# Keeping the residual of a local-attention stack turned on the chip: channels on partitions, the token shift as a column offset

## The chip, the cores and the metric

One Trainium2 chip, all 8 cores, each core running the same program on its own 2 of the 16 sequences, with no exchange between cores. The metric is the device time in microseconds (us) of the slowest core. All matrix work is in float32.

## The reference, cut to what matters

Four blocks follow one another on x (16 sequences, 128 tokens, 128 channels), each added to x through a tanh gate: a cross-attention with top-k and a state-space convolution, a mixture of 8 experts, a second cross-attention of 16 heads, and then the block that the change is about, a stack of 6 layers:

```
def shift_tokens(t):
    a, s = jnp.split(t, 2, -1)
    s = jnp.pad(s, ((0, 0), (1, 0), (0, 0)))[:, :-1]
    return jnp.concatenate([a, s], -1)
...
def ffn_layer(x, g, bln, W1, b1, W2, b2):
    mu = x.mean(-1, keepdims=True)
    var = ((x - mu) ** 2).mean(-1, keepdims=True)
    xn = (x - mu) / jnp.sqrt(var + 1e-05) * g + bln
    hg = xn @ W1 + b1
    a, gate = jnp.split(hg, 2, -1)
    return a * jax.nn.gelu(gate, approximate=False) @ W2 + b2
for i in range(DEPTH):
    x = attn_layer(shift_tokens(x), Wqkv[i], q_scale[i], k_scale[i], Wo[i]) + x
    x = ffn_layer(shift_tokens(x), ln_g[i], ln_b[i], W1[i], b1[i], W2[i], b2[i]) + x
return x
```

`attn_layer` makes q, k and v for 16 heads of 64, divides q and k by their norms, rotates them, takes a softmax over a band of 32 tokens back, and projects the result. `shift_tokens` moves the upper 64 channels of every token one token later.

## The kernel before, in words

The program is written by hand for every engine: SP issues all DMAs, and PE, ACT, DVE and POOL each run a fixed list of steps, joined by semaphores (`done[...]` counts the units that have finished a step). Nothing reorders a list: a step that waits holds everything behind it on its engine.

Up to about 150 us a core runs the first three blocks for its two sequences (steps `x0_*`, `f0_*`, `route_*`, `expert_*`, `x1_*`). The setup of the state-space kernel (DVE `row_cosines`, `wave_powers`, `rows_summed`; POOL `wave_turned`, `row_sines`) runs in between from the start. The cross-attention of sequence 1 (`x1_*(1)`) ends with `x1_out(1)` (L2065) and the normalisation `x1_next_in` / `x1_next_centre`, which writes XD, the residual that the stack starts from. While that runs, the lists already hold the front half of the stack's first unit: PE has `rows_of(0, ...)` ahead of `x1_probs_turned(1, ...)` (L1201 to L1206).

The stack is 12 units, n = 2 * layer + sequence. A unit has a front half: `rows_of` (L1025: q and k, four 128-column products for each half of the heads), `squared` on ACT (L1284), `multiplied` on DVE (L1597: the rotation's products), `turned` on POOL (L634: their sums), `squares_summed` (L1045), the inverse norms on DVE (`norms_inverted`, L1608), `values`, `key_norms_spread`, `keys_normed` and `scores` (L982). It has a back half: `maxima` on DVE, `exps` on ACT (L1292, four groups of four heads), `sums_inverted` on DVE, `probs` on POOL (L641), `probs_turned` on PE, `outputs` (L1077), `projected` (L1091), `attended` on DVE (L1687: adds the residual), the normalisation, `gate_up` and `linear_up` (L967, L975), the GELU, `gated` and `down`. One pass of the loop runs the back half of one unit beside the front half of the next, so the two sequences alternate; the front half of a unit needs the output of the unit two before it.

Before, the residual XD has tokens on partitions. The shift is a product with a shifted identity (`shifted`, L1098); the normalisation is `moments_out` on DVE (L1694: bn_stats, bn_aggr, + eps), `root_of_variance` on POOL (L653), `normed` on DVE, `normed_turned` on PE (L1114, a transpose) and `normed_out` on DVE (L1648, scale and bias by channel). The sum x + attention + b2 (`attended_kept` on POOL, L646) goes two ways. `next_residual` (L1104) turns and shifts it into the bank xT, `down_turned` (L1009) adds the second feed-forward product, turned and shifted, onto it, and ACT copies the bank to xsT (`x_out_turned`, L1277), from which the next unit's q, k and v are made:

```
pe.matmul(bank["xT"][0:64], weight(n, W_2 + D * c, 64), mT[:, c, 1:T + 1], start=False, stop=(c == FC - 1), skip_group_check=True)
ins = pe.matmul(bank["xT"][64:128], weight(n, W_2 + D * c + 64, 64), mT[:, c, 0:T], start=False, stop=(c == FC - 1), skip_group_check=True)
```

`down` (L1018) makes the same product once more with tokens on partitions, and `x_out` on DVE (L1675) adds it to XD. After the last unit, one DVE instruction (L2238) adds XD for both sequences to X, and one DMA stores X. SP loads the next layer's 2.6 MB of weights (L511 to L514) when the layer two before is done.

## Time and profile before

| | us |
|---|---|
| median of 3 runs | 474.62 (473.65 to 475.89) |
| the profiled execution, its own time | 475.43 |
| its span, first to last instruction, slowest core | 473.5 |
| busy: PE / PEld / DVE / ACT / POOL | 360.0 / 290.0 / 294.6 / 276.6 / 182.1 |
| DMA | 25.53 MB, 54 GB/s on average |

The profile is that of the slowest core (cores 467.9 to 473.5 us). PE is TensorE's products, PEld its weight loads, which overlap them. A product of float32 shows as two instructions. Every row of a timeline is: start, duration, engine, line, operation, output <- inputs, shape, how many were merged, and in brackets how long the engine was idle before it and who released it. The granted clock is given in tenths or as a share of TensorE's full speed of 2.4 GHz.

### The profile page before, as it was taken

What the parts mean: (1) busy time and instruction counts of PE and PEld (TensorE: products, weight loads), DVE (VectorE), ACT (ScalarE), POOL (GpSimd) and SP (SyncE); (2) the same over time, 40 slices, a digit from 0 to 9 for tenths busy, and PEclk for the clock granted to TensorE, in tenths of its full rate; (3) what the DMA queues carried; (4) which work ended last, traced back from release to release, by engine and by line L of the source; (5) the groups of instructions that cost most, each with busy time, mean ns of one, the idle gap of its engine ahead of it and who ended that gap; (6) DMA issues with size and microseconds to landing.
All of it is one profiled execution on the core that took longest, in us unless ns stands there. A gap on an engine that the chain in (4) does not pass through costs nothing.

```text
span 473.5 us, 10304 instructions; the slowest of 8 cores (467.9 to 473.5 us)
## 1 busy us (share of the span) xinstructions
PE 360.0 (76%) x3692; PEld 290.0 (61%) x3704; DVE 294.6 (62%) x792; ACT 276.6 (58%) x809; POOL 182.1 (38%) x191
## 2 busy tenths in 40 slices
PE   0161934698987869889897979797989898888584
PEld 0021823398874658667676767676767677676473
DVE  0879676535365766575757576767676667676502
ACT  4942100266563348494949595858585867767652
POOL 0128101314342725463636354454534252515220
PEclk9999999999898798999999999999999999999955
DMA  6995000000006000000600041003200230000000
GB/s 125 291 325 214 5 1 0 0 1 3 2 0 228 0 2 1 2 1 1 226 6 1 1 171 61 1 1 112 119 1 1 70 161 1 0 2 3 0 1 11
DMA packets 4165, 25.53 MB, mean 54 GB/s; under 512 B 939, under 2 KB 2196, under 8 KB 3092
## 3 DMA queue, kind: packets, MB, share of 16 engines
q1 hardware_dynamic: 4116, 24.88, 15.6%
q8 instruction: 30, 0.49, 0.4%
q14 instruction: 19, 0.16, 0.1%
HBM read 24.75 MB, written 0.13 MB: 53 GB/s over the span
## 4 chain that ended last, share of the span: by engine, by line
PE 42%; issue 22%; POOL 14%; DVE 12%; ACT 6%; DMA 2%; SPq 1%; POOLq 0%; DVEq 0%; ACTq 0%
PE pA L997 5%; ACT arena L1297 4%; PE pD L1095 4%; PE pC L1043 4%; POOL arena L644 4%; PE pD L1088 4%; DVE arena L1606 4%; POOL arena L639 3%; PE pD L972 2%; PE pC L1052 2%; PE pD L890 2%; PE pC L1061 2%; PE pD L979 2%; PE pB L900 2%; DVE mx L1669 2%
## 5 line engine op out<-in xcount | busy, mean ns | idle before, releaser
L644 POOL TENSOR_TENSOR arena<-arena,rsum 128x512 f32<-128x512 f32 x48 | 49.5, 1039 | 83.8 <-DVE rsum L1685 83.5
L639 POOL TENSOR_TENSOR arena<-arena 128x512 f32<-128x512 f32 x48 | 60.9, 1270 | 25.5 <-DVE arena L1606 25.5
L1036 PE MATMUL pC<-xsT,WL 128*128 128x128 f32 x384 | 52.9, 287 | 17.8 <-DVE arena L1606 13.0
L1036 PEld LDWEIGHTS pC<-xsT,WL 128*128 128x128 f32 x384 | 46.7, 195 | 24.4 <-issue 20.8
L1606 DVE TENSOR_TENSOR arena<-pC,tables 128x1024 f32<-128x1024 f32 x48 | 56.6, 1219 | 5.8 <-ACT arena L1290 5.8
L1297 ACT ACTIVATE arena<-pA,nm,rq 128x128 f32<-128x128 f32 x96 | 43.0, 474 | 2.4 <-DVE nm L1673 2.4
L1297 ACT ACTIVATE arena<-pB,nm,rq 128x128 f32<-128x128 f32 x96 | 43.4, 493 | 0.0
L1669 DVE TENSOR_REDUCE mx<-pA 128x4 f32<-128x512 f32 x24 | 16.5, 688 | 23.9 <-PE pB L997 23.9
L1259 ACT COPY arena<-pC 128x512 f32<-128x512 f32 x24 | 14.7, 611 | 23.8 <-PE pC L1043 23.8
L1271 ACT ACTIVATE gate<-pD,LC 128x128 f32<-128x128 f32 x36 | 10.6, 365 | 30.6 <-PE pD L972 30.6
L1290 ACT ACTIVATE arena<-pC 128x512 f32<-128x512 f32 x48 | 26.8, 620 | 2.7 <-PE pC L1036 2.7
L997 PEld LDWEIGHTS pA<-arena 32*128 32x128 f32 x384 | 22.4, 186 | 5.1 <-issue 5.1
L1095 PE MATMUL pD<-WL,arena 128*128 128x128 f32 x192 | 25.4, 287 | 0.0
L1088 PE MATMUL pD<-arena 128*64 128x128 f32 x384 | 25.3, 288 | 0.0
L1043 PE MATMUL pC<-WL,xsT 128*128 128x512 f32 x48 | 25.3, 608 | 0.0
L651 POOL TENSOR_TENSOR x_attended_b<-x_attended,B 128x128 f32<-128x128 f32 x12 | 5.5, 454 | 51.3 <-DVE x_attended L1692 51.3
L997 PE MATMUL pA<-arena 32*128 32x128 f32 x384 | 24.6, 276 | 0.0
L997 PE MATMUL pB<-arena 32*128 32x128 f32 x384 | 24.6, 276 | 0.0
L1095 PEld LDWEIGHTS pD<-WL,arena 128*128 128x128 f32 x192 | 23.1, 197 | 2.2 <-ACT arena L1311 1.9
L1452 ACT ACTIVATE arena<-pD,CO 128x128 f32<-128x128 f32 x64 | 18.1, 368 | 10.7 <-PE pD L890 6.2
L1074 PE MATMUL pB<-ident_sb,arena 128*128 128x128 f32 x96 | 17.1, 304 | 9.3 <-POOL arena L644 9.3
L1088 PEld LDWEIGHTS pD<-arena 128*64 128x64 f32 x384 | 22.3, 144 | 2.2 <-issue 2.2
(323 smaller groups left out, 931.9 us busy)
## 6 DMA issues: line engine op xcount, KB each, us to landing
WL<-w_l SPq DMA_DIRECT2D x6, 2624.0 KB, 11.4
arena<-mw SPq DMA_DIRECT2D x1, 2048.0 KB, 17.9
WL<-mw SPq DMA_DIRECT2D x1, 2048.0 KB, 23.7
W<-w SPq DMA_DIRECT2D x1, 972.0 KB
R<-r SPq DMA_DIRECT2D x1, 840.0 KB, 11.8
W<-w SPq DMA_DIRECT2D x1, 568.0 KB, 13.3
rope_sb<-rope SPq DMA_DIRECT2D x1, 384.0 KB
B<-l_b SPq DMA_DIRECT2D x1, 384.0 KB
```

The lines of the kernel that those rows point to most:

```text
L639: pool.tensor_tensor(r[:, 4 * x + 1 + half, :], r[:, 4 * x + 1 + half, :], r[:, 4 * x + 3 * (1 - half), :], ALU.add).then_inc(done[f"{name ...
L644: pool.tensor_tensor(prob[:, 4 * g:4 * g + 4, :], prob[:, 4 * g:4 * g + 4, :], rsum[:, in_group(g)].unsqueeze(2).to_broadcast([T, 4, T]), ...
L997: ins = pe.matmul(group(g)[:, 128 * c:128 * c + 128], r[at, 1 + half, c, :], r[at, 5 + half, c, :], start=False, stop=(c == 3 and half == ...
L1036: ins = pe.matmul(bank[name][:, 128 * c:128 * c + 128], weight(n, W_QKV + x * INNER + 512 * half + 128 * c, 128), xsT[:], start=True, stop ...
L1043: pe.matmul(bank[f"v{j}"], xsT[:], weight(n, W_QKV + 2 * INNER + 512 * j, 512), start=True, stop=True).then_inc(done[f"v{j}"], 1)
L1088: ins = pe.matmul(bank[f"O{j}"][o:o + E, at:at + T], v[:, n % 2, E * h:E * h + E], probT[:, h, :], start=True, stop=True)
L1095: ins = pe.matmul(bank["y"], oT[:, c, :], weight(n, W_O + D * c, D), start=(c == 0), stop=(c == 7))
L1290: act.activation(sq[:, 2 * x + half, :], bank[name[0] + name[1]], ACT.Square).then_inc(done[name[0] + "sq" + name[1]], 1)
L1297: ins = act.activation(prob[:, h, :], group(g)[:, 128 * (h % 4):128 * (h % 4) + 128], ACT.Exp, bias=nm[:, h:h + 1], scale=rq[:, n % 2, h:h ...
L1452: ins = act.activation(gT[e % 2][:, c, :], pD[:, e % 2, 128 * c:128 * c + 128], ACT.Gelu, bias=co("mb1", 4 * e + c))
L1606: dve.tensor_tensor(out_, src, tab, ALU.mult).then_inc(done[f"{name}m{b}"], 1)
L1669: dve.tensor_reduce(mx[:, in_group(g)], chunks(group(g)), AX.X, ALU.max).then_inc(dve_own.sem, dve_own.step("done"))
```

## The change

The residual lives in R, channels on partitions, 129 columns for each sequence: the lower 64 channels use columns 0 to 127, the upper 64 columns 1 to 128, so that reading columns 0 to 127 gives the shifted tokens. `projected` and `down` write this form directly, in halves of 64 channels. `shifted`, `next_residual`, `normed_turned`, `down_turned` and the copy to xsT in every unit go. The normalisation is three products (`centred`, `variance`, `root_spread`) with two ACT steps between. `rows_of` and `values` read R; they wait for `x_out` of the unit two before. At the end R is turned back (two products for each sequence, step PF), X is added and stored for each sequence by itself. All four lists are in a new order: in the loop every engine now starts with the front half's `rows_of` / `squared` / `multiplied` / `turned` mixed with the softmax of the unit before, and the stack's first unit stands behind the whole of `x1_*(1)`. In the earlier blocks some steps change places. The diff, cut:

```
@@ tensors
+        R = sb("residual", [D, B, T + 1])
+        centre_of = sb("centre_sb", [128, 128])
-        xa = sb("x_attended", [T, D])
+        xa = sb("x_attended", [D, T + 1])
...
@@ SP
             for l in range(2, DEPTH):
-                sp.wait_ge(done["z"], (l - 2) * B + B)
-                sp.wait_ge(done["zT"], (l - 2) * B + 2 * B)
+                sp.wait_ge(done["zT"], (l - 2) * B + B)
...
-            for g in range(NG):
-                sp.wait_ge(VF.sem, VF.at("x", g))
+            for b in range(B):
+                sp.wait_ge(VF.sem, VF.at("x", b))
+                sp.dma_start(out.rearrange("b t d -> t b d")[:, b, :], X[:, b, :]).then_inc(s_out, 16)
...
@@ POOL
+            context_spread(0)
+            layer_tables(0, 0)
+            layer_tables(0, 1)
             f0_out_root(1)
...
+                if 0 <= late < UNITS:
+                    probs(late, 1)
+                    probs(late, 3)
+                    probs(late, 0)
+                if old < UNITS:
+                    turned(old, 0, 0)
+                if 0 <= late < UNITS:
+                    probs(late, 2)
+                if old < UNITS:
+                    turned(old, 0, 1)
+                if 0 <= late < UNITS:
+                    attended_kept(late)
+                if old < UNITS:
+                    turned(old, 1, 0)
+                if 0 <= late < UNITS:
+                    root_of_variance(late)
+                if old < UNITS:
+                    turned(old, 1, 1)
...
@@ PE
             def down(n):
                 pe.wait_ge(done["gate"], FC * (n + 1))
                 for c in range(FC):
-                    ins = pe.matmul(bank["z"], mT[:, c, 1:T + 1], weight(n, W_2 + D * c, D), start=(c == 0), stop=(c == FC - 1))
-                ins.then_inc(done["z"], 1)
+                    pe.matmul(bank["z"][0:64, 0:T], weight(n, W_2 + D * c, 64), mT[:, c, 1:T + 1], start=(c == 0), stop=(c == FC - 1), skip_group_check=True)
+                    ins = pe.matmul(bank["z"][64:128], weight(n, W_2 + D * c + 64, 64), mT[:, c, :], start=(c == 0), stop=(c == FC - 1), skip_group_check=True)
+                ins.then_inc(done["zT"], 1)
...
-                    ins = pe.matmul(bank["y"], oT[:, c, :], weight(n, W_O + D * c, D), start=(c == 0), stop=(c == 7))
+                    pe.matmul(bank["y"][0:64, 0:T], weight(n, W_O + D * c, 64), oT[:, c, 1:T + 1], start=(c == 0), stop=(c == 7), skip_group_check=True)
+                    ins = pe.matmul(bank["y"][64:128], weight(n, W_O + D * c + 64, 64), oT[:, c, :], start=(c == 0), stop=(c == 7), skip_group_check=True)
...
+            def centred(n):
+                pe.wait_ge(done["x1"], n + 1)
+                pe.matmul(bank["xc"], centre_of[:], xa[:, 0:T], start=True, stop=True).then_inc(done["xc"], 1)
+            def variance(n):
+                pe.wait_ge(done["csq"], n + 1)
+                pe.wait_ge(done["xcg"], n + 1)
+                pe.matmul(bank["var"], sqn[:], co("mean"), start=True, stop=True).then_inc(done["var"], 1)
+            def root_spread(n):
+                pe.wait_ge(done["root"], n + 1)
+                pe.matmul(bank["rb"], mv[:, 3:4].to_broadcast([128, 128]), ident[:], start=True, stop=True).then_inc(done["rb"], 1)
...
             x1_projected(0)
             x1_queries(1)
             x1_scores(1)
+            x1_probs_turned(1, 0)
+            x1_probs_turned(1, 1)
+            x1_outputs(1)
+            x1_projected(1)
             next_turned(0)
-            rows_of(0, 0, 1)
...
+                    rows_of(old, 0, 1), rows_of(old, 0, 0), rows_of(old, 1, 1), rows_of(old, 1, 0)
+                    probs_turned(late, 1), probs_turned(late, 0), probs_turned(late, 3)
+                    squares_summed(old)
+                    probs_turned(late, 2), outputs(late, 0), outputs(late, 1), projected(late, 0), projected(late, 1)
+                    centred(late), values(old, 0), variance(late), values(old, 1), root_spread(late)
+                    key_norms_spread(old), query_norms_turned(old)
+                    gate_up(late), linear_up(late), scores(old), down(late)
...
@@ ACT
+            def centred_squared(n):
+                act.activation(sqn[:], bank["xc"], ACT.Square).then_inc(done["csq"], 1)
+            def centred_scaled(n):
+                act.mul(xcg[:], bank["xc"], LC[:, l, L_G:L_G + 1]).then_inc(done["xcg"], 1)
...
+                    squared(old, 0, 1), exps(late, 3), squared(old, 0, 0), exps(late, 0)
+                    squared(old, 1, 1), exps(late, 2), squared(old, 1, 0)
+                    probs_turned_out(late, 0), (late, 1), (late, 3), (late, 2)
+                    attended_out(late, 0), attended_out(late, 1), centred_scaled(late), centred_squared(late)
+                    values_out(old, 0), values_out(old, 1), gelu_table(late), gelus(late), exp_table(old), exps(old, 1)
...
@@ DVE
+            def normed(n):
+                dve.tensor_tensor(xn[:], bank["rb"], xcg[:], ALU.mult).then_inc(done["xn"], 1)
+            def normed_out(n):
+                dve.tensor_scalar(xnT[:], xn[:], LC[:, l, L_B:L_B + 1], None, ALU.add).then_inc(done["xnTo"], 1)
...
-                dve.tensor_tensor(XD[:, unit(n)[0], :], bank["z"], xab[:], ALU.add).then_inc(done["x"], 1)
+                dve.tensor_tensor(R[:, n % B, :], bank["z"], xab[:], ALU.add).then_inc(done["x"], 1)
...
+            row_cosines()
             x0_in(1)
-            row_cosines()
             x0_top(0, 0)
+            x0_top(0, 1)
             x0_centre(1)
...
+                    maxima(late, 3), maxima(late, 0), sums_inverted(late, 1), multiplied(old, 0, 1)
+                    sums_inverted(late, 3), multiplied(old, 0, 0), maxima(late, 2), sums_inverted(late, 0)
+                    multiplied(old, 1, 1), sums_inverted(late, 2), multiplied(old, 1, 0), norms_inverted(old)
+                    attended(late), variance_out(late), normed(late), normed_out(late)
+                    keys_normed(old), query_norms_out(old), gated(late), maxima(old, 1), x_out(late)
```

In the loop's lines above, `old` is the unit whose front half runs and `late` the one before it; the guards on the first and last passes are left out, and several calls stand on one line.

## Rows read from the trace of the kernel before

**Rows 1.** Chain of waits in order of time, steady gate products of layers' units.

```profile
218.99 0.91 PE pD L972 x6
...
439.55 0.91 PE pD L972 x6
```

**Rows 2.** Windows: busy us (instructions) of PE, PEld, DVE, ACT, POOL; granted clock; DMA.

```profile
150.00:174.00 24.00, 18.11 (x203) 14.08 (x203) 17.81 (x34) 7.54 (x12) 10.90 (x10) 0.86 0.05 19
321.46:345.97 24.51, 21.58 (x249) 17.33 (x252) 16.70 (x39) 17.41 (x52) 11.87 (x12) 1.00 0.31 112
```

**Rows 3.** Timeline, all engines, one steady cycle up to the attention's end (start us, us).

```profile
321.18 0.28 PE L997 MATMUL pB<-arena 32*128 32x128 f32 x2
...
322.32 0.27 ACT L1282 COPY xsT<-pC 128x128 f32<-128x128 f32 x1 [1.95 <-PE pC L1015]
...
322.48 0.46 ACT L1297 ACTIVATE arena<-pA,nm,rq 128x128 f32<-128x128 f32 x1
...
322.63 2.05 PE L1036 MATMUL pC<-xsT,WL 128*128 128x128 f32 x16 [0.37 <-ACT xsT L1282]
...
324.23 1.10 ACT L1290 ACTIVATE arena<-pC 128x512 f32<-128x512 f32 x2
...
324.52 0.83 PE L1022 MATMUL pD<-WL,mT 128*128 128x128 f32 x6
...
324.93 2.36 DVE L1606 TENSOR_TENSOR arena<-pC,tables 128x1024 f32<-128x1024 f32 x2 [0.37 <-ACT arena L1290]
...
331.95 1.04 POOL L644 TENSOR_TENSOR arena<-arena,rsum 128x512 f32<-128x512 f32 x1
...
332.20 1.08 PE L1052 MATMUL pC<-arena,heads_sum_sb 128*32 128x128 f32 x32
...
333.80 1.97 PE L1088 MATMUL pD<-arena 128*64 128x128 f32 x32
...
335.69 2.05 PE L1095 MATMUL pD<-WL,arena 128*128 128x128 f32 x16
...
336.95 0.29 DVE L1622 SCALAR_TENSOR_TENSOR rnT<-rh,rnT 128x128 f32<-128x128 f32 x1
...
337.78 0.29 DVE L1692 TENSOR_TENSOR x_attended<-pD,XD 128x128 f32<-128x128 f32 x1 [0.54 <-PE pD L1095]
```

**Rows 4.** The same timeline, the normalisation up to the gate product.

```profile
338.13 0.43 PE L1101 MATMUL pD<-x_attended,shift_sb 128*128 128x64 f32 x2 [0.38 <-DVE x_attended L1692]
...
338.82 0.30 DVE L1697 BATCH_NORM_STATS2 stats<-pD 128x6 f32<-128x128 f32 x1 [0.75 <-PE pD L1102]
...
339.54 1.05 PE L1061 MATMUL pC<-rnT,key_heads_sb 128*128 128x128 f32 x8
...
339.61 0.56 POOL L657 TENSOR_TENSOR mv<-mv,minus_half 128x1 f32<-128x1 f32 x1 [1.00 <-DVE mv L1702]
...
340.14 1.26 POOL L639 TENSOR_TENSOR arena<-arena 128x512 f32<-128x512 f32 x1
...
341.08 0.29 PE L1110 MATMUL pC<-ident_sb,x_attended_b 128*64 128x128 f32 x1
...
341.50 0.94 PE L972 MATMUL pD<-xnT,WL 128*128 128x128 f32 x6
```

**Rows 5.** Timeline around the join of the second cross-attention and the six layers.

```profile
151.00 2.02 PE L1036 MATMUL pC<-xsT,WL 128*128 128x128 f32 x16 [0.46 <-ACT xsT L1282]
...
158.94 1.99 PE L948 MATMUL pD<-ident_sb,tables 128*77 128x128 f32 x8 [1.24 <-DVE tables L2057]
...
167.57 0.35 DVE L2071 SCALAR_TENSOR_TENSOR X<-arena,tg,X 128x128 f32<-128x128 f32 x1
...
173.37 0.32 PE L1006 MATMUL pC<-ident_sb,XD 128*64 128x128 f32 x1
```

**Rows 6.** Timeline in the setup of the first block.

```profile
32.21 1.22 DVE L1711 TENSOR_TENSOR arena<-arena 128x1024 f32<-128x1024 f32 x1
...
33.81 5.23 POOL L562 TENSOR_TENSOR arena<-arena 128x2048 f32<-128x2048 f32 x1
```

More of the change, by code:

```diff
@@ L1144, in _ @@
             conv_back(1)
+            context(0)
             route_turned(0)
@@ L1220, in _ @@
                 if 0 <= late < UNITS:
-                    normed_turned(late)
-                    next_residual(late)
                     gate_up(late)
@@ L1226, in _ @@
                     scores(old)
+                if 0 <= late < UNITS:
+                    down(late)
                 if mid < B:
                     next_turned(mid)
[L1229 to L1251 removed]
+            for b in range(B):
+                pe.wait_ge(done["x"], UNITS - B + b + 1)
+                pe.matmul((pC, pB)[b][:, 0, 0:64], R[0:64, b, 0:T], ident[0:64, 0:64], start=True, stop=True)
+                pe.matmul((pC, pB)[b][:, 1, 0:64], R[64:128, b, 1:T + 1], ident[64:128, 64:128], start=True, stop=True, tile_position=(64, 0)).then_inc(PF.sem, PF.step("x"))
         @block.scalar
@@ L2225, in _ @@
[L2225 to L2238 removed]
+                    multiplied(old, 1, 1)
@@ new lines, in _ @@
+                if 0 <= late < UNITS:
+                    sums_inverted(late, 2)
+                if old < UNITS:
+                    multiplied(old, 1, 0)
+                    norms_inverted(old)
+                if 0 <= late < UNITS:
+                    attended(late)
+                    variance_out(late)
+                    normed(late)
+                    normed_out(late)
+                if old < UNITS:
+                    keys_normed(old)
+                    query_norms_out(old)
@@ new lines, in _ @@
+                if 0 <= late < UNITS:
+                    gated(late)
+                if old < UNITS:
+                    maxima(old, 1)
+                if 0 <= late < UNITS:
+                    x_out(late)
+            dve.wait_ge(done["x"], UNITS)
+            for b in range(B):
+                dve.wait_ge(PF.sem, PF.at("x", b))
+                for i in range(2):
+                    at = slice(64 * i, 64 * i + 64)
+                    ins = dve.scalar_tensor_tensor(X[:, b, at], (pC, pB)[b][:, i, 0:64], tg[:, 3:4], X[:, b, at], ALU.mult, ALU.add)
+                ins.then_inc(VF.sem, VF.step("x"))
```

427 lines of the change are left out of this document (163 added, 264 removed), and 4 rows, old and new, of the table done.

## Prediction

> **What bounds the kernel now.** I read the chain of waits first. In the stack the same gate product comes back ten times between its first and last row [rows 1]: (439.55 - 218.99) / 9 = 24.51 us per unit. So a change per unit counts about 11 times, and a change before or after the stack once. The windows come next: in a steady cycle PE is busy 21.6 of 24.5 us and the other engines 11.9 to 17.4, at a granted clock of 1.00 [rows 2]. No engine is full, so the cycle is a chain through several engines, and removed work counts only where that chain waits for it. The timeline of one cycle shows the chain. I count from the end of the scores, S = 321.46 (321.18 + 0.28) [rows 3].
>
> From S: row maxima on DVE, four groups of exps on ACT with four squares of the next unit between them, sums, `probs` on POOL, transposes, `outputs` at S + 12.34, `projected`, `attended` at S + 16.32 [rows 3]. Then the normalisation: shift, bn_stats, root on POOL, transpose, and the gate product at S + 20.04; linear product and scores follow without a gap, and S comes again 24.51 later [rows 1, 4]. Two things that the change removes lie outside this chain. `down` (0.83 us, at 324.52) runs while PE waits for the rotation products before it can go on with k [rows 3]. `next_residual` (about 0.4 us, from 341.08) fits in while DVE finishes the input of the gate product [rows 4]. Without them PE waits longer; I cost their removal at nothing.
>
> **The change, part by part.** *First half of the cycle.* The next unit's rows now start from `x_out` on DVE instead of ACT's copy. `x_out` stands behind one maximum and needs the whole `down` (twelve half-wide products, what `down_turned` does now), so rows start at about S + 1.30 against S + 1.17 (322.63) [rows 3]. ACT covers that: it begins with a group of exps at S + 1.02 as now, 1.75 us long (322.48 to 324.23) [rows 3], and the first rows are done by then. ACT's new list is exps, square, four times over: 1.02 + 4 x 1.75 + 4 x 0.55 (half of L1290's pair) = S + 10.2 [rows 3]. The squares' sum starts at 10.3, against 10.74 now (332.20) [rows 3]. The last group's exps end near 9.7, its inverse sums near 10.0; POOL is held by one `turned` (1.26) [rows 4] until about 10.4, `probs` takes 1.04 [rows 3], the last transposes about 0.5 (half of the 1.99 that eight take at the lower clock, halved again [rows 5]): `outputs` at S + 12.0, 0.3 earlier than now. `outputs` and `projected` keep their lengths (333.80 to 337.78) [rows 3], as half-wide products already run in pairs in `outputs`: `attended` at S + 16.05.
>
> *Normalisation.* Now 341.50 - 338.07 = 3.43 us from the end of `attended` to the gate product [rows 3, 4]. After: `centred` 0.5 (the two shift products take 0.69 with their hand-over [rows 4]), scale and square on ACT 0.6 (two of the ACT copies of 0.27 [rows 3]), `variance` 0.4, + eps 0.2, root on POOL 0.65 with hand-overs (0.56 [rows 4]), then `root_spread`. `key_norms_spread` now stands behind `root_spread` on PE; now it runs while the root is taken (339.54) [rows 4]. So after `root_spread`'s 0.3 come its 0.93 and the query norms' 0.25, and the gate product only then: 0.06 + 0.5 + 0.6 + 0.4 + 0.2 + 0.65 + 0.3 + 1.18 = 3.9 from the end of `attended`, S + 20.2. DVE's two steps fit beside `key_norms_spread`. On POOL the root stands behind `attended_kept` and one `turned`; both `turned` of k are queued behind `attended_kept`, which waits for `attended`. The first ends near S + 18.15, just when the root's input comes (18.2): a tie.
>
> One-column `variance` and `root_spread` have no row: above nothing, and at most a two-product step of 0.69 each [rows 4]. I take 0.4 and 0.3, nearer the issue pitch of the rows (2.05 / 16) [rows 3]. For ACT's scaled copy I take 0.3. With these ends the gate product comes at S + 19.6 to 20.7. Forecast: cycle 24.7, +0.2, or +2.2 over 11 cycles; ends -5 and +7.
>
> Between half-wide `outputs` and full-wide `projected` the rows show no gap: the second starts 1.89 after the first, which lasts 1.97 [rows 3]. The Trainium skill's page "TensorEngine Tiling (Array Packing)", section "Key Properties", says that changing the tiling mode drains the array; by it a half-wide `projected` lets the two overlap further, by an estimate as much again as the 0.08 of now, -1 in all instead of nothing.
>
> *Join of the stack.* This is the largest term. Now unit 0's rows start at 151.00, inside the second cross-attention; its scores are over by 173.37, when the next step begins, though the cross-attention ends only at 167.92 [rows 5]. After, PE's rows of unit 0 stand behind `x1_projected(1)`, ACT's and DVE's steps likewise. The cross-attention itself hardly gets shorter: its POOL half is turned first on PE, and the transposes (1.99, from 158.94 [rows 5]) start later. I put its end at 167 to 168.5, and rows(0) at 167.7. From there alone: rows 1.0, square 0.6, four rotation products with their squares and the rows of k between them 6.5, squares' sum 1.1, inverse norms 4.0 (333.28 to 337.24 [rows 3]), key norms spread 1.05 [rows 4], keys 1.2 (a DVE product of 1,024 columns, as in L1606), scores 2.8 (the 4.47 from the gate product to S, less the two up products): 17 to 18, so 185 at full clock, +11.4. In this stretch PE has 0.86 of its clock now [rows 2], and it will be idler, so I take +13. Ends: +9.5 (no loss of clock, every step touching the next) and +17 (half clock throughout: about 6 us of PE steps on the path, twice as long).
>
> PE's clock is 2.4 GHz in the steady cycle and partly 1.2 GHz around the join [rows 2]. The Trainium skill's page "TensorE: Matmul & The Clock Gate", section "What's actually happening", says that an idle array falls to half rate and activity releases it; by that rule the join is nearer its upper end, +17, and the time about 496.
>
> *Setup.* DVE's `row_cosines` (two products of 1.22 us) is put ahead of `x0_in(1)`, for whose root POOL waits before `wave_turned` (33.81) [rows 6]. So the wave, the rows and the convolution come 2.45 later, less about 1: the root, a step of 0.56 [rows 4], is over 1.6 after its input now, beside that product, and would not be again. I take +1.2; ends 0 and +3. POOL's tables and context steps move into idle stretches, and the context products to where PE waits for the routing: nothing, cover being those waits, 0.5 each way if it is gone.
>
> *End.* A longer normalisation at a lower clock, two turning products and two DVE steps in place of one: +0.9; ends +0.4 and +1.5. The store in two halves and the earlier release of SP's weight loads change nothing: no cycle waits for a weight load now.
>
> Sum against the profiled execution's 475.43 (span 473.5, 1.9 around it): +1.2 + 13 + 2.2 + 0.9 = +17.3, 492.7. The median of the runs lies 0.8 lower, so **492.0**.
>
> **The rivals.** *A: the root's chain runs late.* It passes PE, ACT, PE, DVE, POOL, PE, DVE; if each hand-over costs 0.1 more, or POOL's tie is lost to the second-last `turned`, the gate product slips by 0.8 and the cycle is 25.5: 11 x 0.8 = 9 more, 501. For it: PE stands still at `root_spread` with the key norms behind it. Against: rows 4 show hand-overs of 0.05 to 0.1.
>
> *B: the cycle gets shorter by 0.7.* ACT's value copy leaves the stretch before `outputs`, and the transposes go out sooner than I have it: 23.8 per unit, 11 x 0.9 = 10 less, 482.
>
> *C: not slower.* The removed products are on the path after all: `down`, `next_residual`, the shift and the transpose are about 2 us of PE per unit, the three added products about 1, and with B's 0.7 the cycle is 22.9: 11 x 1.8 = 20 less, 472. It decides from a cycle of 23.1 on, where 11 cycles pay for the 15 us of join, setup and end. For it: PE is busy 88% of the cycle [rows 2]. Against: PE waits right where these products stand [rows 3, 4].
>
> That the change does not do what it says is no rival: the steps are gone from PE's list, and no other part makes them.
>
> **How the numbers follow.** Forecast 0.62 (486 to 497), A 0.16, B 0.14, C 0.08. A measurement of this kernel can tell about 0.5%, 2.4 us, from no change. C's chance is split between faster, 0.05, and same, 0.03; B's lower tail gives 0.01 more to same. So faster 0.05, same 0.04, slower 0.91. The range takes in the forecast with its open prices, most of B and about half of A: **480 to 502**.
>
> **What would show it.** Right: unit 0's scores over near 186 instead of 173.4; gate products 24.5 to 24.9 apart; `outputs` 12.0 after S and `key_norms_spread` directly behind `root_spread`; about 1 us more at the end. Wrong: gate products under 23.5 apart (B, C), or over 25.3 with PE idle in front of `root_spread` (A); or rows of unit 0 on PE before 160, so that the join is not lost.

## The result, and the profile after

The changed kernel takes 497.62 us (median, 496.29 to 499.51; the kernel before 475.25 beside it): 1.0468 of the time before, interval 1.0408 to 1.0528. Times are medians of all executions of a run; the ratios and their intervals leave out executions in which the cores of a die ran some per cent longer at a lower clock. The forecast was 492.0. Its profiled execution has a span of 496.0 against 473.5, so 22.5 us are to be found.

The chain of waits of the kernel after, to be read against [rows 1] (start, duration, line; one gate product for each unit):

```profile
214.94 0.77 PE pD L965 x6
...
240.04 0.77 PE pD L965 x6
...
266.29 0.77 PE pD L965 x6
...
291.38 0.77 PE pD L965 x6
...
315.63 0.77 PE pD L965 x6
...
486.89 1.65 PE pD L965 x6
```

In the kernel before, the same chain has unit 0's and the last unit's gate product here:

```profile
194.41 0.94 PE pD L972 x6
...
464.88 1.62 PE pD L972 x6
```

Unit 0's gate product starts 20.4 later than before (214.78 on TensorE against 194.41). From there the distances are no longer even: 25.1, 26.25, 25.1, 24.25. The ten distances up to unit 10 sum to 249.2 against 245.1 (+4.1). The last unit's own cycle is 22.9 (from 464.02 on TensorE) against 25.3 (-2.45), and what follows its gate product is 9.1 against 8.6 (+0.5). Together 20.4 + 4.1 - 2.45 + 0.5 = 22.5. These are the slowest cores of two executions; on the medians of the eight cores the same parts are 22.1, 4.0, -1.6 and 0.9.

The windows of the kernel after, against [rows 2]:

```profile
core 2: us, PE busy (x) PEld busy (x) DVE busy (x) ACT busy (x) POOL busy (x), PEclk, DMA share, GB/s
150.00:190.00 40.00, 22.85 (x155) 16.40 (x157) 20.98 (x37) 6.58 (x11) 13.38 (x14) 0.67 0.08 30
190.00:214.94 24.94, 20.86 (x224) 17.52 (x217) 13.05 (x32) 15.63 (x50) 10.36 (x11) 0.81 0.00 1
...
240.04:266.29 26.25, 22.81 (x257) 18.86 (x257) 15.36 (x38) 17.98 (x54) 11.82 (x13) 0.87 0.29 104
...
291.38:315.63 24.25, 20.29 (x256) 16.32 (x257) 15.86 (x38) 17.86 (x54) 11.82 (x13) 1.00 0.32 113
...
437.84:464.20 26.36, 22.92 (x256) 18.91 (x257) 15.38 (x38) 18.00 (x54) 9.99 (x10) 0.87 0.01 1
```

The column after POOL is the clock. In the join it is granted at 0.67 (0.86 before, up to 174), in unit 0's cycle at 0.81. Some cycles have 1.00 and take 24.25; others have 0.93 or 0.87 and take up to 26.3. Before, every full cycle had 1.00 and 24.5.

The join, from the timeline of TensorE, against [rows 5]:

```profile
160.25 1.99 PE L941 MATMUL pA<-ident_sb,tables 128*77 128x128 f32 x8 [8.19 <-POOL tables L635]
...
168.34 0.48 PE L1000 MATMUL pC<-ident_sb,XD 128*64 128x128 f32 x1
...
169.72 3.76 PE L1028 MATMUL pC<-residual,WL 128*128 128x128 f32 x16 [0.68 <-issue]
...
192.67 0.32 PE L1000 MATMUL pC<-ident_sb,XD 128*64 128x128 f32 x1
```

TensorE stands still for 8.19 us before the last transposes of the cross-attention. Unit 0's rows start at 169.72, not at 151.00, and take 3.76 instead of 2.02: half speed. Its scores are over at 192.67, not at 173.37. Of these 19.3, 1.4 came with the setup (the second cross-attention's score products start at 148.03 against 146.61), so the join lost 17.9. From there to unit 0's gate product it is 22.1 instead of 21.0, at the granted clock of 0.81 of unit 0's cycle: 1.4 + 17.9 + 1.1 = 20.4.

One cycle at the full clock, against [rows 3, 4]; S, the end of the scores, is 320.04 here:

```profile
319.76 0.28 PE L990 MATMUL pA<-arena 32*128 32x128 f32 x2
...
321.32 2.02 PE L1028 MATMUL pC<-residual,WL 128*128 128x128 f32 x16 [0.45 <-issue]
...
324.86 1.13 PE L1028 MATMUL pC<-residual,WL 128*128 128x128 f32 x8 [1.51 <-DVE arena L1604]
...
327.10 1.13 PE L1028 MATMUL pC<-residual,WL 128*128 128x128 f32 x8 [1.12 <-DVE arena L1604]
...
330.28 1.08 PE L1043 MATMUL pC<-arena,heads_sum_sb 128*32 128x128 f32 x32 [0.17 <-ACT arena L1290]
...
331.88 1.97 PE L1079 MATMUL pD<-arena 128*64 128x128 f32 x32
...
333.68 0.31 PE L1088 MATMUL pD<-arena,WL 128*64 128x128 f32 x1
...
335.69 0.29 DVE L1696 TENSOR_TENSOR x_attended<-pD,residual 128x129 f32<-128x129 f32 x1 [0.24 <-PE pD L1089]
...
337.81 0.57 POOL L663 TENSOR_TENSOR mv<-mv,minus_half 128x1 f32<-128x1 f32 x1
...
338.43 0.49 PE L1106 MATMUL pD<-ident_sb,mv 128*128 128x128 f32 x2
...
338.76 1.06 PE L1052 MATMUL pC<-rnT,key_heads_sb 128*128 128x128 f32 x8
...
339.76 0.93 PE L965 MATMUL pD<-xnT,WL 128*128 128x128 f32 x6
```

The squares' sum comes at S + 10.24 (before 10.74), `outputs` at 11.84 (12.34), `attended` at 15.65 (16.32), the gate product at 19.72 (20.04). `projected` starts 1.80 after `outputs`, which lasts 1.97: an overlap of 0.17, where it was 0.08. The key norms follow directly behind the spread of the root (338.43, 338.76). TensorE waits 1.51 and 1.12 us for VectorE's rotation products ahead of the two halves of the rows of k. Before, `down` stood in the first wait and left 0.94 of it, and the second half of k followed the first at once (both in one row of the kernel before):

```profile
326.30 2.26 PE L1036 MATMUL pC<-xsT,WL 128*128 128x128 f32 x16 [0.94 <-DVE arena L1606]
```

Such a pair of waits in a cycle that comes out long, TensorE's timeline and then the windows around it (columns as above):

```profile
224.13 1.13 PE L1028 MATMUL pC<-residual,WL 128*128 128x128 f32 x8 [1.52 <-DVE arena L1604]
...
226.38 1.79 PE L1028 MATMUL pC<-residual,WL 128*128 128x128 f32 x8 [1.12 <-DVE arena L1604]
```

```profile
225.25:226.50 1.25, 0.13 (x2) 0.15 (x2) 1.25 (x2) 1.25 (x9) 0.51 (x1) 1.00 0.00 0
226.75:230.00 3.25, 3.25 (x17) 3.25 (x17) 2.24 (x6) 2.75 (x11) 2.80 (x3) 0.50 0.00 0
230.25:235.00 4.75, 4.75 (x93) 4.17 (x92) 3.58 (x12) 2.98 (x6) 1.45 (x2) 1.00 0.03 7
```

The second eight products of k should take 1.13 and take 1.79: the clock drops from 2.4 to 1.2 GHz as they start, behind two waits, and is back after 230. The transposes and part of the squares' sum run at that clock too, and the cycle takes 25.1. The cycle at the full clock above has the same two waits, 1.51 and 1.12, so their length alone does not decide which cycle falls, and no run here shows what does. Every core of the kernel after has two to five such cycles, not all at the same units; I found none in the full cycles of the kernel before.

### The profile page after: what moved, and what is told of

Same layout as the page of the kernel before. It is cut to its first block, busy times and chain, and to the rows that moved or that the text cites. A ratio compares the mean times of both kernels' runs of the same rounds, so it can differ in the third digit from the quotient of the medians.

```text
span 496.0 us, 10539 instructions; the slowest of 8 cores (489.8 to 496.0 us)
## 1 busy us (share of the span) xinstructions
PE 362.4 (73%) x3828; PEld 292.1 (59%) x3828; DVE 287.9 (58%) x771; ACT 282.2 (57%) x824; POOL 179.6 (36%) x193
## 3 DMA queue, kind: packets, MB, share of 16 engines
HBM read 24.75 MB, written 0.13 MB: 50 GB/s over the span
## 4 chain that ended last, share of the span: by engine, by line
PE 45%; issue 23%; ACT 15%; DVE 9%; POOL 6%; DMA 1%; POOLq 0%; SPq 0%; DVEq 0%; ACTq 0%
ACT arena L1297 10%; PE pA L990 5%; PE pD L1079 4%; PE pC L1034 4%; PE pD L1088 3%; ACT arena L1290 3%; PE pC L1028 3%; PE pC L1043 3%; PE pC L1052 2%; PE pB L1065 2%; PE pA L1065 2%; PE pD L965 2%; PE pD L883 2%; DVE arena L1604 2%; PE pD L972 2%
## 5 line engine op out<-in xcount | busy, mean ns | idle before, releaser
L1028 PE MATMUL pC<-residual,WL 128*128 128x128 f32 x384 | 58.6, 308 | 35.5 <-DVE arena L1604 29.9
L1028 PEld LDWEIGHTS pC<-residual,WL 128*128 128x128 f32 x384 | 52.0, 214 | 42.2 <-issue 38.1
L1604 DVE TENSOR_TENSOR arena<-pC,tables 128x1024 f32<-128x1024 f32 x48 | 58.7, 1224 | 15.3 <-ACT arena L1290 13.8
L1297 ACT ACTIVATE arena<-pA,nm,rq 128x128 f32<-128x128 f32 x96 | 43.2, 482 | 24.1 <-DVE nm L1677 24.1
L1290 ACT ACTIVATE arena<-pC 128x512 f32<-128x512 f32 x48 | 29.9, 622 | 5.3 <-PE pC L1028 5.3
L990 PE MATMUL pA<-arena 32*128 32x128 f32 x384 | 26.3, 288 | 0.0
L990 PE MATMUL pB<-arena 32*128 32x128 f32 x384 | 26.3, 288 | 0.0
L1065 PE MATMUL pA<-ident_sb,arena 128*128 128x128 f32 x96 | 20.0, 363 | 7.6 <-POOL arena L651 7.6
L1034 PE MATMUL pC<-WL,residual 128*128 128x512 f32 x48 | 25.4, 614 | 0.0
L625 POOL TENSOR_SCALAR tables<-rope_sb,LC 128x256 f32<-128x256 f32 x24 | 21.9, 925 | 8.6 <-DVE X L2065 8.6
L657 POOL TENSOR_TENSOR x_attended_b<-x_attended,B 128x129 f32<-128x129 f32 x12 | 5.2, 433 | 54.1 <-DVE x_attended L1696 54.1
L990 PEld LDWEIGHTS pB<-arena 32*128 32x128 f32 x384 | 24.0, 198 | 0.0
L1089 PE MATMUL pD<-arena,WL 128*64 128x129 f32 x192 | 23.6, 275 | 0.0
L1088 PE MATMUL pD<-arena,WL 128*64 128x128 f32 x192 | 23.4, 274 | 0.0
```

What stands on the lines that cost most here:

```text
L990: ins = pe.matmul(group(g)[:, 128 * c:128 * c + 128], r[at, 1 + half, c, :], r[at, 5 + half, c, :], start=False, stop=(c == 3 and half == ...
L1028: ins = pe.matmul(bank[name][:, 128 * c:128 * c + 128], weight(n, W_QKV + x * INNER + 512 * half + 128 * c, 128), R[:, n % B, 0:T], start= ...
L1034: pe.matmul(bank[f"v{j}"], R[:, n % B, 0:T], weight(n, W_QKV + 2 * INNER + 512 * j, 512), start=True, stop=True).then_inc(done[f"v{j}"], 1)
L1065: ins = pe.transpose(group(g)[:, 128 * i:128 * i + 128], prob[:, 4 * g + i, :], ident[:])
L1088: pe.matmul(bank["y"][0:64, 0:T], weight(n, W_O + D * c, 64), oT[:, c, 1:T + 1], start=(c == 0), stop=(c == 7), skip_group_check=True)
L1089: ins = pe.matmul(bank["y"][64:128], weight(n, W_O + D * c + 64, 64), oT[:, c, :], start=(c == 0), stop=(c == 7), skip_group_check=True)
```

## The experiments

Each ratio is to the kernel before, run beside it.

**Unit 0's front half put back into the cross-attention**, on all four engines; here TensorE's list:

```
             x1_scores(1)
+            next_turned(0)
+            rows_of(0, 0, 1)
+            rows_of(0, 0, 0)
...
             x1_outputs(1)
+            values(0, 0)
             x1_projected(1)
-            next_turned(0)
```

> The changed kernel, with the front half of the stack's first unit put back into the second cross-attention of sequence 1 on all four engines, as it stood before the change. Theory (the join is the largest part of the loss): the first unit's scores end near 175 instead of 192.7 us, and the time falls by 15 to 20, to 478 to 483. Rival (the loss is made in the units of the stack, not at the join): the time falls by less than 6 and stays above 491.

Measured: 478.37, ratio 1.0067 (1.0038 to 1.0096). Some 19 of the loss are gone, and unit 0's gate product is at 197.27 on the slowest core (TensorE). The cycles of 25.1 to 26.4 remain. Theory right; the rival falls.

**The same order as after, but TensorE kept busy in its waits of the join** with constant products of 512 columns that nothing reads:

```
             x1_scores(1)
+            filler(pC[:, 0, :], 6)
             x1_probs_turned(1, 0)
...
+                    filler(pD[:, 0, :], 3 if old == 0 else 0)
                     key_norms_spread(old)
```

> The changed kernel, order untouched, with products of constants (128x512, results never read) in PE's waits of the join only: between the last scores of the cross-attention and the end of the first unit's front half. Theory (about 5 us of the join's loss is the lower clock that PE has there, 0.67 granted between 150 and 190): the granted clock of that stretch rises above 0.85, the first unit's scores end 4 to 6 us earlier, near 187 to 189, and the time falls by 4 to 6. Rival (the join costs what its order costs and the clock is a bystander): the scores end within 1 us of 192.7, and the time stays within 1.5.

Measured: 491.05, ratio 1.0337 (1.0279 to 1.0394), 6 to 7 less than the changed kernel. The window of the join, and the start of the next step after unit 0's scores, in TensorE's timeline:

```profile
150.00:190.00 40.00, 32.27 (x248) 19.35 (x247) 23.24 (x43) 8.57 (x20) 13.38 (x14) 0.95 0.08 30
```

```profile
187.48 0.32 PE L1000 MATMUL pC<-ident_sb,XD 128*64 128x128 f32 x1
```

Nothing was moved earlier, and the granted clock went from 0.67 to 0.95. On this core the cross-attention's scores came at 147.84, so the join costs 187.48 - 173.37 - 1.23 = 12.9: of its 17.9, 5.0 are the clock. From there to unit 0's gate product it is 20.8, not 22.1, so about 1 more is the clock's.

**The kernel before with only unit 0's front half moved behind the cross-attention** (TensorE's list; ACT, VectorE and GpSimd likewise):

```
             x1_scores(1)
-            next_turned(0)
-            rows_of(0, 0, 1)
...
             x1_projected(1)
+            next_turned(0)
+            rows_of(0, 0, 1)
```

> The kernel before, with one thing of the change done alone: the front half of the stack's first unit stands behind the whole second cross-attention of sequence 1 on all four engines. Theory: 14 to 19 us slower than the kernel before, 489 to 494, with a granted clock near 0.67 in the stretch of the join, while the gate products stay 24.5 apart. Rival (the join's loss comes from the turned residual, its copies and waits): less than 6 us slower.

Measured: 490.84, ratio 1.0337 (1.0293 to 1.0380): 16 us from the order alone. TensorE's timeline of the join:

```profile
167.54 3.58 PE L1036 MATMUL pC<-xsT,WL 128*128 128x128 f32 x16 [0.46 <-ACT xsT L1282]
...
190.74 0.47 PE L1006 MATMUL pC<-ident_sb,XD 128*64 128x128 f32 x1
```

The 16 row products take 3.58, as in the changed kernel, and the next step begins at 190.74. All the cycles behind it are 24.5 apart. So the join's price belongs to the order, not to the turned residual.

**A product as large as the removed second one put back**, between the rows of q and the rows of k, from the second back half on; nothing reads it:

```
                     rows_of(old, 0, 0)
+                    if late > 0:
+                        second_product(late)
                     rows_of(old, 1, 1)
```

> The changed kernel with a product as large as the second feed-forward product that it removed (six instructions, tokens on partitions, result never read) put back where that one ran, between the rows of q and the rows of k, from the second back half on. Theory (the removed product was hidden in a wait and kept PE's clock up): no gate products are over 24.6 us apart, the granted clock is 1.00 in all full cycles from there on, and the time falls by 3 to 6. Rival 1 (products cost their length wherever they stand): +0.8 per unit, 8 to 9 us slower. Rival 2 (the slow cycles have another cause): clock and time as in the changed kernel, within 1.5.

Measured: 492.26, ratio 1.0372 (1.0332 to 1.0412), some 5 less than the changed kernel. More work, less time. TensorE's timeline of one cycle:

```profile
270.86 0.83 PE L1014 MATMUL pD<-WL,mT 128*128 128x128 f32 x6
...
272.54 1.13 PE L1033 MATMUL pC<-residual,WL 128*128 128x128 f32 x8 [0.84 <-DVE arena L1611]
```

The product takes 0.83 of the wait, which leaves 0.84. The slowest core has one long cycle left beside the one that was not filled; I had expected none over 24.6, so that part was missed.

**The setup's VectorE order put back:**

```
-            row_cosines()
             x0_in(1)
+            row_cosines()
             x0_top(0, 0)
-            x0_top(0, 1)
             x0_centre(1)
+            x0_top(0, 1)
```

> Only the order of the setup is put back: VectorE's cosine rows behind the first centring step of sequence 1 instead of ahead of it, and the two centring steps in the old order. Theory (the moved cosine rows lie on the path of the setup, about 1.4 us of it): the cross-attention's scores of sequence 1 come near 146.6 instead of 148.0, everything behind them 1.4 earlier, the cycles as in the changed kernel, and the time near 496.2. Rival (what was late in the setup was something else, the load of the tables or the experts' products): the scores stay at 148.0 within 0.4 and the time moves by less than 0.5.

Measured: 495.64, ratio 1.0460 (1.0407 to 1.0513): no difference that the times can tell. The scores came at 147.53 on the slowest core, 0.5 earlier only, which neither the theory (146.6) nor the rival (148.0 within 0.4) had. Cores of one execution differ by up to 2.6 us here (143.99 to 146.61 in the kernel before), so one core can't carry this. The table has the start of GpSimd's root steps (of `x0_in(1)`, `f0_root(1)`, `f0_out_root(1)`, `x1_root(0)`, `x1_root(1)`) and of the scores, read from the timelines of all eight cores, as medians:

| kernel | x0, seq 1 | f0, seq 1 | f0 out, seq 1 | x1, seq 0 | x1, seq 1 | scores, seq 1 |
|---|---|---|---|---|---|---|
| before | 32.33 | 95.48 | 107.65 | 120.26 | 141.49 | 144.34 |
| after | 35.45 | 96.72 | 111.31 | 124.08 | 145.09 | 147.79 |
| VectorE's order back | 32.48 | 95.43 | 110.44 | 123.22 | 144.23 | 147.02 |
| GpSimd's order back, all but one table | 35.04 | 96.31 | 109.59 | 123.42 | 147.62 | 150.56 |
| setup and join back, all but one table | 32.52 | 95.67 | 107.89 | 120.50 | 143.53 | 146.69 |
| the same with that table too | 32.44 | 95.57 | 107.68 | 120.29 | 141.52 | 144.45 |

On the median core the setup lost 3.5, not 1.4. One execution does not settle the size: four other runs have the changed kernel's setup untouched (the join put back, TensorE kept busy, the second product put back, key norms first), and their scores have medians of 148.0, 146.3, 146.6 and 146.8. So the loss is 2.0 to 3.6, and the 147.02 of this run lies among them. The row cosines show at f0: 96.1 to 96.8 in those five, 95.48 before, 95.43 here, so they cost 0.6 to 1.3, and this run takes that back. A second loss lies between f0 and f0 out: 13.8 to 14.6 in those five (15.0 here) against 12.2. There the timeline of the kernel after has VectorE's routing steps beside GpSimd's spread context and tables, which the change moved to this place; below it the same two steps in the kernel before, where GpSimd stands still:

```profile
102.42 1.27 POOL L612 TENSOR_TENSOR arena<-arena,W 77x512 f32<-77x512 f32 x1
...
103.09 1.07 DVE L1994 TENSOR_TENSOR arena<-arena 128x1 f32<-128x1 f32 x1
...
103.67 3.62 POOL L625 TENSOR_SCALAR tables<-rope_sb,LC 128x256 f32<-128x256 f32 x4
...
104.39 1.14 DVE L1997 TENSOR_SCALAR arena<-R,arena 128x8 f32<-128x8 f32 x1
```

```profile
100.36 0.16 DVE L2000 TENSOR_TENSOR arena<-arena 128x1 f32<-128x1 f32 x1
...
100.76 0.29 DVE L2003 TENSOR_SCALAR arena<-R,arena 128x8 f32<-128x8 f32 x1
```

A step on one column takes 1.07 instead of 0.16, one on eight columns 1.14 instead of 0.29. The Trainium skill, page "SBUF — State Buffer", section "Who interferes with whom", says that GpSimd shares a port pair with VectorE, and that an instruction of VectorE with two inputs in SBUF contends with a GpSimd instruction that reads SBUF. The trace agrees for the first of the two, which multiplies two columns in SBUF.

**GpSimd's setup order put back alone:**

```
-            context_spread(0)
-            layer_tables(0, 0)
-            layer_tables(0, 1)
             f0_out_root(1)
...
             x1_root(0)
+            context_spread(1)
+            layer_tables(0, 0)
             x1_probs(0)
+            layer_tables(0, 1)
```

> Only GpSimd's order of the setup is put back: the spread context and the layer tables behind the routing roots, as before. Theory (moved ahead, they run beside VectorE's routing steps of sequence 0, and those steps take 1.07 and 1.13 us instead of 0.16 and 0.29 there): these steps are short again, and the cross-attention's scores of sequence 1, whose median over the cores is 144.3 before and 147.8 after, come 1 to 2.2 earlier, with the time 1 to 2 below that of the changed kernel. Rival (what the routing steps lose is waited for anyway): the steps are short, and the scores' median stays above 147.3.

Measured: 500.74, ratio 1.0550 (1.0462 to 1.0639), and the scores at 150.56, 2.8 later. The routing steps take 0.16 and 0.28 again (L1994 and L1997 on the slowest core), and the stretch from f0 to f0 out is 13.3, below the 13.8 to 14.6 of the runs with the change's setup; so the first half of the theory holds. The second fails: what comes behind loses more, 3.2 between the two roots of x1. My edit also left one table of sequence 1 ahead of the second root of x1, where the kernel before has it behind. The last run shows what that table costs in the order of before, some 2; the rest of the 3.2 was not taken apart.

**Key norms ahead of the root's spread on TensorE:**

```
                 if old < UNITS:
+                    key_norms_spread(old)
+                if 0 <= late < UNITS:
+                    root_spread(late)
...
-                    key_norms_spread(old)
```

> Only TensorE's order is changed: the spread of the key norms is put ahead of the spread of the root, which waits 0.76 us for GpSimd's root. Theory (the gate's path goes attended, centred, scaled, squared, variance, root, spread, multiplied, turned out, and the key norms' product of 1.06 us stood behind the spread only because of the order): the root's spread is then later by about 0.3 at most, as the key norms fill the wait, the gate waits for VectorE's output, and a cycle at the full clock stays at 24.25 within 0.15; what it fills is a wait that costs nothing. Rival (the key norms behind the spread hold up the gate): the cycle at the full clock falls by 0.3 to 0.7, and the time by 3 to 8 us.

Measured: 499.54, ratio 1.0510 (1.0457 to 1.0563), and 24.75 for a cycle at the full clock. TensorE's timeline:

```profile
339.07 1.05 PE L1052 MATMUL pC<-rnT,key_heads_sb 128*128 128x128 f32 x8
...
339.96 0.39 PE L1106 MATMUL pD<-ident_sb,mv 128*128 128x128 f32 x2
...
341.06 0.94 PE L965 MATMUL pD<-xnT,WL 128*128 128x128 f32 x6 [0.60 <-DVE xnT L1659]
```

Both expectations missed: the root is ready at 339.11, its spread waits behind the key norms until 339.96, and the gate product comes 0.5 later. The order of the change is the better one. The wait of 0.76 that I wanted to fill stands in the row of the weight loads only: in the changed kernel TensorE's products of `values` run from 337.40 to 338.50, up to the root's spread at 338.43, so there was nothing to fill.

**The three undoings together** (join, VectorE's setup order, a second product); TensorE's and VectorE's lists:

```
             x1_scores(1)
+            next_turned(0)
+            rows_of(0, 0, 1)
...
                     rows_of(old, 0, 0)
+                    if late > 0:
+                        second_product(late)
...
             x0_in(1)
+            row_cosines()
```

> Three edits at once: unit 0's front half put back into the cross-attention of sequence 1, the setup's order put back, and a product as large as the removed second one put between the rows of q and the rows of k (its result is read by nothing). Theory (three separate terms: the join 19, the setup 1.4, the emptied waits 4 to 5.4): near 472.5 (471 to 474.5), one cycle of over 24.6 left at the front, which no product fills, and perhaps one behind it; 0.3 to 0.8% below the kernel before. Rival (the terms overlap, what is won in the setup is waited for again in the join, and the slow cycles come back at other places): 476 to 478.5.

Measured: 474.50, ratio 1.0009 (0.9985 to 1.0033). The cycles came as expected (24.25, one or two of 25.1 on each core), and the time at the upper end, level with the kernel before and not below it. The scores come at a median of 145.9 instead of 144.3, and the stretch from f0 to f0 out takes 14.1 against 12.2: the tables beside the routing were still there.

**The two waits filled to the brim** with four and three constant products of 512 columns:

```
                     rows_of(old, 0, 0)
-                    second_product(late)
+                    filler(pD[:, 0, :], 4)
                     rows_of(old, 1, 1)
+                    filler(pD[:, 0, :], 3)
```

> As the run with all three, but what fills is two groups of constant products of 512 columns, four between the rows of q and the first rows of k and three between the two halves of the rows of k, from unit 1 on (their results are read by nothing). Theory (the clock falls where TensorE waits longest in a cycle, and the waits of 1.5 and 1.1 us are those): every cycle from gate to gate at 24.2 to 24.4 with a granted clock of 1.00, and 471.5 (470 to 473). Rival 1 (the fall of the clock is set by the wait for the root and the waits of the middle, which stay): slow cycles of 25 to 26.4 remain and the time is that of the run with all three or above. Rival 2 (the fillers delay the rows of k, as they do not fit into the waits): cycles of 24.6 to 25.3 throughout at the full clock, 476 or more.

Measured: 494.36, ratio 1.0422 (1.0379 to 1.0464). Rival 2, and more than it had (cycles of 24.6 to 25.3): about 26.3 for every cycle, at a granted clock of 1.00. TensorE's timeline:

```profile
282.83 3.60 PE L1018 MATMUL pD<-W,ident_sb 128*128 128x512 f32 x8
...
286.26 1.05 PE L1037 MATMUL pC<-residual,WL 128*128 128x128 f32 x8
```

I had the price of the filler wrong: four take 3.60 (0.86 to 0.9 each), not under 1, and don't fit into 1.5. But no cycle lost its clock.

**Whole setup, join, and second product:** TensorE's, ACT's and VectorE's setup lists as in the kernel before, and GpSimd's but for that one table. From TensorE's list, against the run of the three undoings:

```
-            context(0)
             route_turned(0)
             route_logits(0)
             expert_up(0, 0)
+            context(0)
...
             route_weights_turned(1)
+            context(1)
             expert_down(1, 0)
```

> The whole setup and the join in the order of before on every engine, the stack's cycle as in the changed kernel, and a product as large as the removed second one between the rows of q and the rows of k (read by nothing). Theory (setup 3.5, join 19 and emptied waits 5 are all that the change loses, and a cycle at the full clock wins 0.25): the scores of sequence 1 at a median of 144.3 within 0.5, cycles of 24.25 with about one slow one, and the time 470.5 to 472.5, 0.3 to 0.8% below the kernel before. Rival (the cycles win nothing that reaches the end, or the setup's order counts for little): 473.5 to 475.

Measured: 473.94, ratio 0.9998 (0.9967 to 1.0028); scores at a median of 146.7, not 144.3. The rival's time, and the table above shows the place: up to x1 of sequence 0 everything is as before (120.50), then 2.0 are lost before the next root.

**One constant product more**, in the second wait:

```
                     rows_of(old, 1, 1)
+                    filler(pD[:, 0, :], 1)
                     rows_of(old, 1, 0)
```

> As the run before it with one constant product of 512 columns more (0.86 us, its result read by nothing) in the wait of 1.1 us between the two halves of the rows of k, which it does not exceed. Theory (the last slow cycle comes from the waits that are left, and this one fits): no cycle above 24.4 on the slowest core, and 470 to 471.8, 0.5 to 1 below the run before it. Rival (it fits but the clock does not look at these waits, or it delays the rows of k by a little): one slow cycle stays, or all cycles are 24.3 to 24.6, and the time is the same or up to 3 above.

Measured: 474.24, ratio 1.0004 (0.9972 to 1.0035). TensorE's timeline of one cycle:

```profile
276.48 0.83 PE L1018 MATMUL pD<-WL,mT 128*128 128x128 f32 x6
...
278.18 1.13 PE L1042 MATMUL pC<-residual,WL 128*128 128x128 f32 x8 [0.86 <-DVE arena L1633]
...
279.14 1.02 PE L1023 MATMUL pD<-W,ident_sb 128*128 128x512 f32 x2
...
280.42 0.79 PE L1042 MATMUL pC<-residual,WL 128*128 128x128 f32 x5 [0.26 <-DVE arena L1633]
```

With 0.86 and 0.26 left of the waits, no long cycle is left up to unit 10 on any core (24.2 to 24.55). The time is the same nevertheless, against the theory: the last unit's own cycle became about 24.1 on most cores, where it was 23.3. The fall of the clock only went there.

**The last table put back, and the last unit's waits filled:**

```
             layer_tables(1, 0)
-            layer_tables(1, 1)
             x1_root(1)
...
             x1_probs(1)
+            layer_tables(1, 1)
...
+                if late == UNITS - 1:
+                    filler(pC[:, 0, :], 3)
                 if 0 <= late < UNITS:
                     probs_turned(late, 1)
```

> As the run before it, with two edits. One: the layer table of sequence 1 that the two runs with GpSimd's old order had left ahead of the root of the second cross-attention goes behind it, as in the kernel before. Two: constant products of 512 columns (read by nothing) in TensorE's waits of the last unit, three and two around its first transposes and one ahead of its last product. Theory one (that table of 1.82 us stood on the path): the scores of sequence 1 at a median of 144.3 to 144.8 instead of 146.8. Theory two (from the last unit's exps on the granted clock is 0.5 and the transposes, the outputs and the last products on the path run at half speed): the outputs of the last unit take 2.0 instead of 3.15 us, and from its predecessor's gate product to the end it is 1.5 to 3 less. Both: 469.5 to 471, 0.5 to 1% below the kernel before. Rivals: the scores stay (then something else of the setup is late), or the end keeps its length, as ACT and GpSimd set it; with neither, 473.5 to 475.

Measured: 470.70, ratio 0.9904 (0.9875 to 0.9933): about 1% faster than the kernel before. The scores are at 144.45 (theory one). The windows of the last unit and of what follows its gate product:

```profile
437.38:459.81 22.43, 17.32 (x191) 12.01 (x189) 7.64 (x22) 15.82 (x49) 5.11 (x6) 1.00 0.00 1
459.81:468.20 8.39, 5.73 (x34) 4.24 (x34) 2.03 (x8) 0.89 (x3) 0.00 (x0) 0.80 0.06 18
```

The last cycle takes 22.4 at a granted clock of 1.00 (before 25.3 at 0.76 on the slowest core), the last `outputs` 1.97 instead of 3.15 (theory two), on seven of the eight cores. Median over the cores: unit 0's gate product at 191.8 (before 191.9), the last one at 456.9 (461.2). Of these 4.3, some 2.3 are the ten cycles and 2.1 the last unit's. Filling the last unit of the kernel before, whose clock is low there too, was not tried, so the 1% is not shown to be the turned residual's alone.

## Why the prediction was right and wrong

*The join (+13 forecast, 17.9 measured)* was the largest term, and rightly the largest, but it came out beyond its own upper end of +17. The list of steps was right: its items add up to 18.3, not the "17 to 18" that became +11.4, so to +12.6, and with TensorE kept warm it costs 12.9. What failed is "it will be idler, so I take +13": that put 1.6 on the clock beside the 11.4 of the steps, and it cost 5.0, with about 1 more in unit 0's back half, for which the sum had no term. Of the two estimates that the prediction set side by side, +13 and +17, the second was the better one: the trace has half speed right where TensorE had waited for 8.19. It went by the rule of the Trainium skill's page "TensorE: Matmul & The Clock Gate", section "What's actually happening", that an idle array falls to half rate, and the trace agrees. In the sum, 17.3 forecast and 22.5 measured, the join's 4.9 and unit 0's 1.1 are the miss; that the other terms together are right is luck, as below.

*"I cost their removal at nothing"* failed. The two removed products indeed lay beside other work: no step waits for their place. But `down` had filled about half of the first wait of the rows of k (the second came with the new order of the rotation products). Without it the clock falls there; on the slowest core five cycles are long by 0.8, 2.0, 0.8, 0.9 and 2.1, 6.6 in all, and a product that nobody reads wins some 5 back. The Trainium skill's page "TensorE: Matmul & The Clock Gate", section "HAM oscillation — how this bites in real kernels" describes a kernel whose array goes back to half rate in waits between groups of products; the trace agrees in kind, but that kernel's waits are for DMAs and some 3 to 5 us long, while here the clock fell with none longer than 1.5 us, for VectorE. Which cycles fall stays open.

*The cycle (+0.2 forecast)* is -0.25 at the full clock: `outputs` at S + 11.84 (forecast 12.0), `attended` at 15.65 (16.05), the normalisation 3.78 (3.9), so gate at 19.72 (20.2). Half-wide `projected` overlaps `outputs` by 0.17. The Trainium skill, page "TensorEngine Tiling (Array Packing)", section "Key Properties", has a change of the tiling mode drain the array; by it the estimate was "as much again as the 0.08", and the trace agrees within 0.01, though no run sets the tiling mode apart from the rest of the new order. Ten cycles come to +4.1 with the clock's falls, forecast +2.0; with the last unit's -2.45 the eleven come to +1.65, forecast +2.2. That is about the right size for the wrong reasons: -0.25 a cycle, +6.6 from the falls and the shorter last cycle were none of them in it.

*The setup (+1.2 forecast)* looks right on the slowest core (1.4) and isn't: 3.5 on the median core, 2.0 to 3.6 over five executions of this setup. The row cosines cost 0.6 to 1.3, near the 1.2, but partly by luck: `wave_turned` starts 1.5 to 2.3 later, not 1.45, and takes 4.50 instead of 5.23, which the prediction did not have; "POOL's tables and context steps move into idle stretches ... nothing" failed, as POOL's idle stretch was VectorE's busy one. How the rest, 1.6 to 2.5 between f0 and f0 out, divides between tables and TensorE's new order of the context products was not measured apart: with the tables gone 0.5 to 1.4 are back, with all of it back the stretch is 12.2.

*The end (+0.9)* is +0.5 behind the last gate product on the slowest cores, +0.9 on the medians. The last unit's own cycle is 2.45 shorter (1.6 on the medians), which the prediction did not have.

*The rivals.* A did not come: the root starts 0.12 after the `turned` ahead of it, and the key norms behind it cost nothing that another order would save. B had the right sign (-0.25 of its -0.7). C did not come: cycles stayed far above 23.1. The range of 480 to 502 holds the result; the forecast's own range, 486 to 497, misses it by 0.6.

## What to carry to other kernels

Before removing work because it hides in a wait, look at what the wait does to TensorE's clock once it is empty: the cheapest fix was to compute something there that nobody needs. Where an engine's idle stretch is to take moved work, look at its neighbours in that stretch too, and size a filler from a row of its own shape. Compare a setup on the median of the cores, as the slowest core of one execution can hide more than half of a loss, and over several executions, as the medians of one and the same setup differed by 1.6 us here.

## What the hardware showed unasked

- The granted clock fell behind waits of only 1.5 and 1.1 us and in different cycles on different cores of one execution, while other cycles with the same waits kept it. Each long cycle lost 0.8 to 2.1 us.
- VectorE steps on one and eight columns took four to seven times their time beside GpSimd's spread context and table products.
- Where a clock loss was removed in the middle, it came back in the last unit's cycle, until that was filled as well.
